# An attention block beside three LoRA feed-forward blocks: state added by fp32 transposes, mean of squares from a one-column operand, and new orders of work

### What does this kernel compute?

```python
xn = layernorm(x)
# attention: 16 heads of 16 features, no softmax
q = elu(xn @ Wq + bq) + 1
k = elu(xn @ Wk + bk) + 1
k = k / sqrt(sum(k * k, axis=-1) + 1e-6)
y = xn + ((q @ k.T) @ v) @ Wo + bo            # per head
att = layernorm(y) * gamma + beta
# feed-forward, w[l] = dequantised weights, with a LoRA product beside each
h = xn
for blk in range(3):
    y = qlora_linear(h, 2 * blk)
    y = gelu(layernorm(y) * ln_gamma[blk] + ln_beta[blk])
    h = qlora_linear(y, 2 * blk + 1) + h
return x + att + h
```

### What was edited?

`rows_state` transposes the fp32 state `hT` with the fp32 identity, in place of two fp32r products with an identity for the high and the low part; it waits for the state itself, and the fp32r identity and its semaphore go. `variance` multiplies by one column of `mean_w` and writes four columns, one for each token tile; `ffn_var` reads those. The lists of all four engines, and with them the rotation of the PSUM banks, are in a new order. Of the lists the diff below shows TensorE's whole and of the others a part.

```diff
 def bank_uses(last):
     uses = [
-        ("k", 0), ("k", 1), ("var", 0, 0), ("var", 1, 0), ("k", 2), ("rs", 0, 0),
-        ("k", 3), ("rs", 1, 0), ("q", 0, 1), ("q", 0, 0), ("q", 1, 0), ("var", 0, 1),
+        ("k", 0), ("var", 0, 0), ("k", 1), ("k", 2), ("rs", 0, 0), ("k", 3),
+        ("var", 1, 0), ("rs", 1, 0), ("q", 1, 0), ("q", 0, 1), ("q", 0, 0), ("var", 0, 1),
         ("rs", 0, 1), ("var", 1, 1), ("rs", 1, 1), ("q", 1, 1), ("vk",), ("m",),
-        ("out", 0), ("var", 0, 2), ("out", 1), ("rs", 0, 2), ("xt", 0, 0), ("var", 1, 2),
-        ("out", 2), ("rs", 1, 2), ("out", 3), ("xt", 0, 1), ("xt", 1, 0), ("xt", 1, 1)
+        ("xt", 0, 0), ("out", 0), ("var", 0, 2), ("out", 1), ("rs", 0, 2), ("out", 2),
+        ("var", 1, 2), ("xt", 0, 1), ("out", 3), ("rs", 1, 2), ("xt", 1, 1), ("xt", 1, 0)
     ]
...
@@ GpSimd @@
             def body(i, first, last):
+                add_squares(i, 0, 0)
                 base_x(i, 0, first)
-                add_squares(i, 0, 0)
+                ffn_root(i, 0, 0)
                 add_squares(i, 1, 0)
-                ffn_root(i, 0, 0)
+                base_x(i, 1, first)
                 ffn_root(i, 1, 0)
-                base_x(i, 1, first)
+                base_xn(i, 0, first)
                 g_lower(pool, i, 0, 0, 0)
...
@@ ScalarE @@
             def body(i, first, last):
+                square(i, 0, 0, 0)
+                square(i, 0, 0, 1)
                 k_exp(i, 0, last)
-                square(i, 0, 0, 0)
-                k_square(i, 0)
-                square(i, 0, 0, 1)
                 square(i, 1, 0, 0)
                 square(i, 1, 0, 1)
+                k_square(i, 0)
                 k_exp(i, 1, last)
...
@@ VectorE @@
             def ffn_var(i, h, j, last):
                 r, n = rotating(i, ("var", h, j), last)
                 dve.wait_ge(rot_full[r], n + 1)
-                dve.tensor_scalar(vef[:, h, :], RB[r][:].rearrange("p (t n) -> p t n", t=HT)[:, :, 0], EPS_LN, None,
+                dve.tensor_scalar(vef[:, h, :], RB[r][:, 0:HT], EPS_LN, None,
                                   ALU.add).then_inc(fvar_ready[h], 1)
...
@@ TensorE @@
-            def rows_state(i, p, first):
+            def rows_state(i, p):
 
                 h, at = p // 2, FB[p // 2][p % 2]
-                if first and p == 0:
-                    pe.wait_ge(identr_made, 1)
                 pe.wait_ge(yn_ready[h], nth(i, NBLK * NC, (NBLK - 1) * NC + p % 2))
+                pe.wait_ge(h_ready[h], nth(i, (NBLK - 1) * NC, (NBLK - 1) * NC - 1))
                 for t in range(2):
                     tile = slice((2 * p + t) * P, (2 * p + t + 1) * P)
                     for c in range(NC):
-                        for n, state in enumerate((hTh, hTl)):
-                            pe.matmul(at[:, t * D + c * P:t * D + (c + 1) * P], state[c][:, tile], identr[:],
-                                      start=(t == 0 and c == 0 and n == 0), stop=False, skip_group_check=True)
+                        pe.matmul(at[:, t * D + c * P:t * D + (c + 1) * P], hT[c][:, tile], ident[:],
+                                  start=(t == 0 and c == 0), stop=False, is_transpose=True, skip_group_check=True)
...
             def variance(i, h, j, first, last):
...
                 for t in range(HT):
-                    ins = pe.matmul(RB[r][:, t * P:(t + 1) * P], sqs[:, h, t * P:(t + 1) * P], mean_w[:],
+                    ins = pe.matmul(RB[r][:, t:t + 1], sqs[:, h, t * P:(t + 1) * P], mean_w[:, 0:1],
                                     start=True, stop=True)
...
             def body(i, first, last):
-                project_k(i, 0, first, last)
                 first_high(i, 0, 0, first)
                 first_low(i, 0, 0)
+                project_k(i, 0, first, last)
                 first_high(i, 1, 0, first)
+                variance(i, 0, 0, first, last)
                 first_low(i, 1, 0)
                 project_k(i, 1, first, last)
-                variance(i, 0, 0, first, last)
-                variance(i, 1, 0, first, last)
                 project_k(i, 2, first, last)
                 spread_rstd(i, 0, 0, first, last)
                 project_k(i, 3, first, last)
+                variance(i, 1, 0, first, last)
                 spread_rstd(i, 1, 0, first, last)
+                project_q(i, 1, 0, first, last)
                 project_q(i, 0, 1, first, last)
                 project_q(i, 0, 0, first, last)
-                project_q(i, 1, 0, first, last)
                 second_high(i, 0, 0, first)
                 second_low(i, 0, 0)
                 second_high(i, 1, 0, first)
                 second_low(i, 1, 0)
                 first_high(i, 0, 1, first)
+                first_low(i, 0, 1)
                 add_g(i, 0, first)
-                first_low(i, 0, 1)
                 first_high(i, 1, 1, first)
+                add_g(i, 1, first)
+                variance(i, 0, 1, first, last)
                 first_low(i, 1, 1)
-                variance(i, 0, 1, first, last)
-                add_g(i, 1, first)
                 add_g(i, 2, first)
                 spread_rstd(i, 0, 1, first, last)
                 add_g(i, 3, first)
+                add_g(i, 4, first)
                 variance(i, 1, 1, first, last)
-                add_g(i, 4, first)
                 add_g(i, 5, first)
+                add_g(i, 6, first)
                 spread_rstd(i, 1, 1, first, last)
-                add_g(i, 6, first)
+                project_q(i, 1, 1, first, last)
                 add_g(i, 7, first)
-                project_q(i, 1, 1, first, last)
                 second_high(i, 0, 1, first)
+                second_low(i, 0, 1)
                 make_vk(i, first, last)
-                second_low(i, 0, 1)
-                make_m(i, first, last)
                 second_high(i, 1, 1, first)
                 second_low(i, 1, 1)
+                make_m(i, first, last)
+                if not last:
+                    xt(i + 1, 0, 0, last)
                 first_high(i, 0, 2, first)
...
                 spread_rstd(i, 0, 2, first, last)
-                if not last:
-                    xt(i + 1, 0, 0, last)
+                attend(i, 2, first, last)
                 variance(i, 1, 2, first, last)
-                attend(i, 2, first, last)
+                if not last:
+                    xt(i + 1, 0, 1, last)
+                rows_state(i, 0)
+                rows_state(i, 1)
+                attend(i, 3, first, last)
                 spread_rstd(i, 1, 2, first, last)
-                rows_state(i, 1, first)
-                rows_state(i, 0, first)
-                attend(i, 3, first, last)
+                rows_high(i, 1, first)
                 rows_high(i, 0, first)
-                if not last:
-                    xt(i + 1, 0, 1, last)
+                rows_state(i, 2)
+                if not last:
+                    xt(i + 1, 1, 1, last)
+                rows_state(i, 3)
+                rows_low(i, 1)
                 rows_low(i, 0)
-                rows_state(i, 2, first)
-                rows_high(i, 1, first)
-                rows_state(i, 3, first)
+                rows_high(i, 2, first)
                 if not last:
                     xt(i + 1, 1, 0, last)
-                rows_high(i, 2, first)
-                rows_low(i, 1)
                 rows_high(i, 3, first)
+                rows_low(i, 3)
                 rows_low(i, 2)
-                rows_low(i, 3)
-                if not last:
-                    xt(i + 1, 1, 1, last)
```

More of the change, by code:

```diff
@@ L92, in block_kernel @@
         ident = sb("ident", [P, P])
-        identr = sb("identr", [P, P], F32R)
         head_mask = sb("head_mask", [P, P])
@@ L197, in block_kernel @@
         first_sums = sem("first_sums")
-        identr_made = sem("identr_made")
         xT_high, xT_low = sem("xT_high"), sem("xT_low")
@@ L393, in body @@
                 g_lower(pool, i, 1, 0, 0)
+                h_lower(pool, i, 0, 0, 0)
                 h_lower(pool, i, 0, 0, 1)
-                h_lower(pool, i, 0, 0, 0)
                 h_lower(pool, i, 1, 0, 0)
+                add_squares(i, 0, 1)
                 h_lower(pool, i, 1, 0, 1)
-                add_squares(i, 0, 1)
                 ffn_root(i, 0, 1)
                 add_squares(i, 1, 1)
[L401 to L406, removed]
                 if not last:
                     ln1_root(i + 1, 0)
+                ffn_root(i, 1, 1)
+                base_xn(i, 1, first)
+                g_lower(pool, i, 0, 1, 1)
+                g_lower(pool, i, 1, 1, 1)
+                g_lower(pool, i, 1, 1, 0)
+                if not last:
+                    ln1_root(i + 1, 1)
                 h_lower(pool, i, 0, 1, 1)
@@ L413, in body @@
                 add_squares(i, 1, 2)
-                if not last:
-                    ln1_root(i + 1, 1)
                 ffn_root(i, 1, 2)
                 ln2_root(i, 1)
+                ln2_root(i, 2)
+                g_lower(pool, i, 0, 2, 1)
                 g_lower(pool, i, 0, 2, 0)
```

(136 more changed lines are left out.)

### What does the profiler show before the change?

One profiled execution on the slowest core, in us unless ns is written; L12 is line 12 of the kernel. 1 busy time (PEld: TensorE's weight loads), 2 busy tenths in 40 slices (PEclk: granted clock), 3 DMA queues, 4 the chain that ended last, 5 costly groups with the idle time before them and its releaser, 6 DMA issues.

```text
span 684.0 us, 10506 instructions
## 1 busy us (share of the span) xinstructions
PE 629.1 (92%) x3564; PEld 534.2 (78%) x3564; DVE 496.7 (73%) x1096; ACT 423.0 (62%) x642; POOL 433.6 (63%) x359
## 2 busy tenths in 40 slices
PE   3749899989999899998999899998999899998997
PEld 2438688977799688986889788986889788996886
DVE  4273869966886958956787768957698668868377
ACT  0434774576755875675855866567855856557643
POOL 3834676657767586566866587656766577664754
PEclk9678999999999999999999999999999999999999
DMA  7400000110002000020002000030001100010001
GB/s 203 117 18 18 29 1 0 63 62 1 1 2 92 31 0 0 31 92 0 0 0 92 31 0 0 0 111 12 0 0 61 61 0 0 0 61 1 1 0 62
DMA packets 15154, 21.45 MB, mean 31 GB/s; under 512 B 7008, under 2 KB 11040, under 8 KB 15136
## 3 DMA queue, kind: packets, MB, share of 16 engines
q1 hardware_dynamic: 9136, 18.10, 7.7%
q10 hardware_dynamic: 6000, 3.11, 1.7%
HBM read 12.82 MB, written 8.39 MB: 31 GB/s over the span
## 4 chain that ended last, share of the span: by engine, by line
PE 37%; POOL 25%; ACT 15%; issue 14%; DVE 5%; ACTq 3%; POOLq 0%; DVEq 0%
PE bank L979 11%; POOL gl L243 8%; PE bank L985 6%; PE bank L1157 5%; ACT fw L467 4%; PE bank L1073 4%; POOL XNB L340 4%; POOL sqs L345 4%; POOL RES L332 3%; PE bank L1112 3%; POOL rsf L315 2%; PE bank L1099 2%; POOL rs L315 2%; ACT gh L472 2%; ACT L500 2%
## 5 line engine op out<-in xcount | busy, mean ns | idle before, releaser
L243 POOL TENSOR_TENSOR gl<-fw,gh 128x512 fp32r<-128x512 f32 x80 | 105.4, 1326 | 100.5 <-ACT gh L472 99.9
L457 ACT ACTIVATE fw<-bank,b1c 128x512 f32<-128x512 f32 x96 | 62.4, 684 | 75.8 <-PE bank L985 75.8
L345 POOL TENSOR_TENSOR sqs<-fw 128x512 f32<-128x512 f32 x48 | 61.3, 1278 | 42.6 <-ACT fw L457 42.6
L660 DVE SCALAR_TENSOR_TENSOR fw<-bank,b1c,rb 128x512 f32<-128x512 f32 x96 | 68.8, 745 | 22.5 <-ACT rb L463 22.5
L467 ACT ACTIVATE fw<-fw,lnb,lng 128x512 f32<-128x512 f32 x96 | 75.2, 807 | 12.0 <-DVE fw L660 11.7
L315 POOL TENSOR_TENSOR rsf<-vef,neghalf 128x4 f32<-128x4 f32 x48 | 55.8, 1167 | 31.9 <-DVE vef L654 30.7
L332 POOL TENSOR_TENSOR RES<-X,beta_r 128x1024 f32<-128x1024 f32 x16 | 45.2, 2826 | 32.9 <-DMA out_dram<-RES 25.8
L253 POOL TENSOR_TENSOR hTl<-hT,hTh 128x512 fp32r<-128x512 f32 x40 | 58.4, 1477 | 8.1 <-ACT hTh L476 8.1
L979 PE MATMUL bank<-gh,WTl 128*128 128x512 f32 x128 | 45.1, 434 | 19.1 <-ACT gh L472 19.1
L1112 PE MATMUL bank<-K,XN 128*128 128x256 f32 x256 | 61.9, 379 | 0.0
L1157 PE MATMUL bank<-M,qT 128*128 128x256 f32 x256 | 60.9, 381 | 0.0
(11 more groups left out here) (143 smaller groups left out, 1722.0 us busy)
## 6 DMA issues: line engine op xcount, KB each, us to landing
X<-in_L_attn_x_dram SPq DMA_DIRECT2D x16, 512.0 KB, 3.7
out_dram<-RES SPq DMA_DIRECT2D x16, 512.0 KB, 2.6
fw<-in_L_ffn_qweights_dram ACTq DMA_DIRECT2D x2, 512.0 KB, 14.2
hT<-in_L_ffn_qweights_dram ACTq DMA_DIRECT2D x1, 512.0 KB, 8.1
b_r<-in_L_ffn_biases_dram SPq DMA_DIRECT2D x1, 384.0 KB, 11.2
Wp<-in_L_attn_Wq_dram ACTq DMA_DIRECT2D x1, 256.0 KB, 6.3
Wp<-in_L_attn_Wk_dram ACTq DMA_DIRECT2D x1, 256.0 KB, 6.6
Wp<-in_L_attn_Wv_dram ACTq DMA_DIRECT2D x1, 256.0 KB, 7.6
```

The source lines that it names most:

```text
L243: engine.tensor_tensor(gl[:, h, m, :], fw[:, h, m, :], gh[:, h, m, :].bitcast(F32), ALU.subtract).then_inc(g_low[h][m], 1)
L345: pool.tensor_tensor(sqs[:, h, :], fw[:, h, 0, :], fw[:, h, 1, :], ALU.add).then_inc(sqs_ready[h], 1)
L457: act.activation(fw[:, h, m, :], FB[h][m][:], ACT.Square, bias=b1c[:, j, m:m + 1]).then_inc(sq_ready[h], 1)
L660: dve.scalar_tensor_tensor(fw[:, h, m, :], FB[h][m][:], b1c[:, j, m:m + 1], rb[:, h, :], ALU.add, ALU.mult).then_inc(yn_ready[h], 1)
```

### What were the times without the change?

| | |
|---|---|
| median of 3 runs | 685.94 us (684.26 to 689.07) |
| the profiled execution, its own time | 686.22 us |
| span of the profiled execution | 684.0 us |
| PE (TensorE matmul) busy | 629.1 us, 92% |
| PEld (TensorE weight load) busy | 534.2 us, 78% |
| DVE (VectorE) busy | 496.7 us, 73% |
| POOL (GpSimd) busy | 433.6 us, 63% |
| ACT (ScalarE) busy | 423.0 us, 62% |
| PE busy in the stretch from 230 to 305 us | 72.45 us of 75 |
| granted TensorE clock, mean of the run | 0.975 of full speed |
| shares of the chain of waits that ended last | PE 37%, POOL 25%, ACT 15%, issue 14%, DVE 5% |

### Did it help?

Change in run time: -3.9%.

The changed kernel takes 659.45 us (median of 4 runs, 659.05 to 659.95) beside 685.16 us for the kernel before on the same chip; the ratio is 0.9614 (95% interval 0.9575 to 0.9654), 3.9% faster. The forecast was 668 us.

The account below looks back on a forecast made before the run. TensorE was taken to bound the steady batches. Transposes saving 14 to 17 us and variance 3 to 9 us shed 17 to 26 us, counted as 18 net: 686 - 18 = 668 us, range 652 to 686.

Parts of the forecast that it names:

- 18 us for the lighter products: Whole run: net gain counted from the 17 to 26 us that TensorE sheds, taking 686 to 668 us.
- TensorE bounds the batches, so work taken from it shows.: Steady batches: TensorE idles only 19.1 us waiting for ScalarE, so removed work should show unless chains between engines end later.
- One transpose for two products saves 14 to 17 us of TensorE.: State into RES: a pair of tiles costs 0.35 to 0.44 us instead of 0.89; 32 pairs save 14 to 17 us.
- 384 passes at 0.094 instead of 0.117 us save 3 to 9 us.: Variance: one-column passes, paced by loading sqs as weights, take 0.094 instead of 0.117 us; 384 save 3 to 9 us.
- The gelu waits stay near 19 us: TensorE's waits for gelu: fillers put between squares and variance should keep them near 19 us.
- the addition to RES on GpSimd may hold back the root: GpSimd: the RES addition now stands between squares and root and could delay rstd; no separate size given.

### Why was the forecast right, and where its reasons were wrong?

The main cause of the gain is the new order of the four engines' lists, not the lighter products. With the new lists and the old products the kernel took 660.36 us, ratio 0.9602 to the kernel before; the whole change has 0.9614. With the new products in the old lists it took 685.61 us, ratio 0.9976. That the forecast of 668 us came near and its range held was luck: it counted 18 us for the lighter products, which bring 2.2 us in the old lists (687.85 - 685.61) and nothing beyond the noise in the new ones, and it gave the new orders no gain of their own, which bring 27.5 us (687.85 - 660.36).

- **"TensorE bounds the batches, so work taken from it shows."** This step failed. It was read from TensorE's small waits over the whole run (19.1 us for the gelu), a sum over two stages with different limits: those 19.1 us are 2.4 us in one stage of every batch. That stage of a batch's 78 us, here called the head, is the 22.7 us from the first feed-forward product of a batch to the second half's second product of the first block, and it is a chain through all engines. In the 55 us behind it, the rest, TensorE is the limit: there the new products alone saved 1.76 us (55.49 to 53.73). The head is as long with 117 recorded products as with 129 (22.70 and 22.49 us), so TensorE's work does not set its length.

- **What the orders changed.** The K projection of 1.4 us that stood ahead of that chain now stands inside it, in time that TensorE would have waited: with the new lists and the old products its idle time in the head fell from 2.66 us to 1.53 us (22.70 - 20.04 and 22.49 - 20.96). With only the head of the lists reordered a batch took 77.15 us instead of 78.19, and the kernel 674.76 us beside 686.17 us. The later part of the lists gives the rest: from 54.49 us with the head alone to 52.64 us with all of the new order, in which TensorE is busy for the whole 52.64 us. Of these 1.85 us, 0.65 are recorded idle time (54.49 - 53.84); the other 1.2 us are a shorter recorded busy time of the same 310 products, as a gap shorter than the overlap of two records does not show as idle. Which of the moves gives how much was not separated. In all the orders give 3.06 us a batch. In the traced executions the seven steps from one batch's `make_vk` to the next are together 24.2 us shorter: 21.4 us by the orders, and 2.8 us by the two dips of the clock, 1.4 us each, that only the kernel before had. These two executions lie 24.4 us apart (686.22 and 661.78 us), the medians 27.5; the other 3 us no trace shows. The slower executions of the kernel before have the lower mean clock (0.965 at 690.67 us, 0.977 at 684.45 us), as more dips would give.

- **The head's chain ends on ScalarE.** The end of the chain of waits in a head of the kernel before:

```profile
308.52 1.28 ACT L500
...
309.81 0.69 ACT eq L500
310.50 0.53 ACT gh L472
311.03 0.14 issue
311.16 3.56 PE bank L979 x8
```

and in a head of the changed kernel:

```profile
296.60 1.28 ACT L498
...
297.90 0.69 ACT eq L498
298.59 0.53 ACT gh L470
299.11 0.14 issue
299.25 2.07 PE bank L976 x8
```

  The columns are start, length and the piece; L500 and L498 are the Exp of q. A table load, the Exp of q, the high part of the gelu, and then the product: the same links at the same lengths in both heads. The high part waits for that load and Exp, together 1.97 us, because it stands behind them in ScalarE's list; whether the head gets shorter with it ahead of them was not tried. (The 3.56 us of the first one are products at a fallen clock, mean 0.57 from 311 to 315 us.) The changed kernel with the second half's mean of squares one K projection earlier, and with its root and eps earlier on GpSimd and VectorE, agrees from the other side: the wait for the root fell from 1.44 to at most 0.2 us, but the last Exp of K on ScalarE waited 0.98 us for its product, the head became 1.14 us longer, and the kernel took 674.83 us.

- **"One transpose for two products saves 14 to 17 us of TensorE."** Right as a size of work: eight transposes step over 0.87 us instead of 1.82, and the work falls by 1.85 us a batch, 14.8 us in all. As time it was worth little: with the transposes alone the kernel took 686.45 us, ratio 0.9973.

- **"384 passes at 0.094 instead of 0.117 us save 3 to 9 us."** Mis-sized: with one column alone a batch at the full clock became 0.19 us shorter, 1.5 us over eight, and the kernel took 686.21 us, ratio 0.9982. Where a group of eight passes has the same neighbours in both kernels it holds TensorE 0.81 us with one column and with 128; elsewhere 128 columns held it up to 0.99 us, one column in the old lists up to 0.92 us. The 0.117 us was busy time divided by groups and so holds the groups that are longer behind another kind of product (1.13 us beside 1.05 us for eight). That the moving columns do not set the pace holds: 0.10 us a pass at either width. That the weight load sets it, no run here shows. The Trainium skill, "TensorE: Matmul & The Clock Gate", section "LDWEIGHTS (loading the stationary operand)", has the load time depend on the weight's columns alone and divides them by 1.2; for 128 columns that is an estimate of 107 ns, and the trace agrees within some 6%.

- **Where the lighter products' gain went.** In the new lists they shorten the rest from 52.64 to 51.81 us and leave the head at 22.49, 0.83 us a batch instead of 1.85, in part since TensorE now waits for the last normalisation before it transposes (3.3 us in all). And the clock takes back two thirds of that: in the new lists no batch after the first showed a dip with the old products, and four of seven did with the new ones, and a batch with a dip took about 75.45 instead of 74.36 us. Eight times 0.83 us less four times 1.1 us are 2.2 us, and the spans of the two traced executions differ by as much (659.6 and 657.4 us). After a wait for the root of 1.44 us TensorE came back at half the rate:

```profile
363.60 0.95 PE L1068 MATMUL bank<-mean_w,sqs 128*128 128x1 f32 x8
365.98 0.91 PE L1077 MATMUL bank<-ident,rsf 128*128 128x128 f32 x4 [1.44 <-POOL rsf L313]
366.55 1.20 PE L1119 MATMUL bank<-xTh,Wqkl 128*128 128x512 f32 x2
367.55 1.05 PE L1119 MATMUL bank<-xTh,Wqkh 128*128 128x512 f32 x2
368.40 1.05 PE L1119 MATMUL bank<-xTl,Wqkh 128*128 128x512 f32 x2
369.25 0.79 PE L1119 MATMUL bank<-xTh,Wqkl 128*128 128x512 f32 x2
369.88 0.63 PE L1119 MATMUL bank<-xTh,Wqkh 128*128 128x512 f32 x2
```

  This is the timeline of TensorE in the changed kernel; the pairs of 512 columns take 1.05 us (1.2 GHz) for about 3 us and then 0.63 us (2.4 GHz).

- **"The gelu waits stay near 19 us, and the addition to RES on GpSimd may hold back the root."** The first is wrong: the gelu waits fell to 0.8 us. The second happened and cost nothing: in one head of the changed kernel the first half's root began as the addition ended, at 359.0 us, and was done at 360.0 us, while TensorE came to it at 361.77 us. The second half's root waited for its input on VectorE: the addition ended at 363.9 us, the root began at 364.8 us.

### What carries over to other kernels?

A busy share of 92% can hide a stage that is bound by a chain; cut the loop at points that all variants share and compare each part's length and work. A lighter operation pays only in the part where its engine is the limit, and there an order that places independent work into the chain's waits can be worth more than the operation. Before moving a product into a wait, look at which in-order list elsewhere is waiting for what it displaces.

### What was not expected of the hardware?

The granted clock fell more often when TensorE's products became lighter: of the seven batches after the first, in two of the kernel before, in seven with the transposes alone in the old lists, in six with both new products there, in three with the one column there; in the new lists in none with the old products, in four with the new, and in none with the new ones and the wait for the root filled. These are counts of one traced execution each. The mean granted clock of all executions bears the transposes out: 0.953 to 0.961 in the 20 executions with them in the old lists, 0.965 to 0.977 in the 25 of the kernel before beside them, and in the new lists 0.960 to 0.963 with the new products, 0.972 to 0.974 with the old. With the one column alone it is 0.965 to 0.973, which does not differ clearly. The wait before the fall does not decide it alone: with the new lists and the old products TensorE waits the same 1.44 us and comes back at full speed. What decides stays open. The Trainium skill says in "TensorE: Matmul & The Clock Gate", section "What's actually happening", that the throttled state is the default and activity releases it; the direction agrees with the dips that follow waits, and no run here shows the rule.

Some of VectorE's instructions changed their length in the new lists without being changed. The groups by form, of the kernel before and then of the changed kernel:

```profile
L648 DVE TENSOR_SCALAR XN<-X,sh,rs 128x256 f32<-128x256 f32 x64 | 22.0, 405 | 1.2 <-POOL sh L325 0.6
L253 DVE TENSOR_TENSOR hTl<-hT,hTh 128x512 fp32r<-128x512 f32 x24 | 26.1, 1087 | 5.4 <-ACT hTh L476 5.1
```

```profile
L645 DVE TENSOR_SCALAR XN<-X,sh,rs 128x256 f32<-128x256 f32 x64 | 34.2, 593 | 0.6 <-POOL sh L323 0.6
L251 DVE TENSOR_TENSOR hTl<-hT,hTh 128x512 fp32r<-128x512 f32 x24 | 15.8, 679 | 0.1
```

Normalising one tile of X (`XN`) takes 0.40 us in the median in both kernels, but at most 0.414 us before and 1.395 us after. The low part of the state (`hTl`) became shorter by about as much in all as `XN` became longer; VectorE's whole busy time went from 496.7 to 502.5 us. The two timelines of VectorE and GpSimd in the changed kernel show one group of four normalisations:

```profile
319.06 2.36 DVE L645 TENSOR_SCALAR XN<-X,sh,rs 128x256 f32<-128x256 f32 x4
```

```profile
318.54 1.76 POOL L241 TENSOR_TENSOR gl<-fw,gh 128x512 fp32r<-128x512 f32 x1 [0.70 <-ACT gh L470]
```

The first of the four takes 1.39 us and ends 0.15 us after the GpSimd subtraction that it overlaps; the other three take 0.40 us. So it is in the whole run: 14 of the 64 normalisations overlap a GpSimd subtraction, and these 14 take 1.15 to 1.40 us; the other 50 take 0.40 us. In the kernel before none overlaps one. The subtraction shown takes 1.76 us instead of its mean of 1.38. With the new lists and the old products the mean of `XN` was 594 ns too, with only the head of the lists reordered 405 ns, so it comes with the later part of the order. It did not keep the kernel from becoming faster; whether it costs anything was not tried.
